# Spectral convolution on one core: GpSimd makes x's low half one group further ahead

**Profile.** One profiled execution on the slowest core, in us unless ns is written; L12 is line 12 of the kernel. 1 busy time (PEld: TensorE's weight loads), 2 busy tenths in 40 slices (PEclk: granted clock), 3 DMA queues, 4 the chain that ended last, 5 costly groups with the idle time before them and its releaser, 6 DMA issues.

```text
span 2503.6 us, 54169 instructions
## 1 busy us (share of the span) xinstructions
PE 2345.0 (94%) x19465; PEld 1396.3 (56%) x19465; DVE 2173.8 (87%) x4098; ACT 2379.4 (95%) x5127; POOL 2080.1 (83%) x2052
## 2 busy tenths in 40 slices
PE   6999999999999999999999999999999999999995
PEld 4455555555555555555555555555555555555553
DVE  5789888888888888888888888888888888888885
ACT  7999999999999999999999999999999999999983
POOL 6988888888888888888888888888888888888862
PEclk8999999999999999999999999999999999999998
DMA  5255555555555555555555555555555555555546
GB/s 140 77 168 158 173 166 164 176 157 175 165 165 175 158 175 163 167 173 158 176 162 168 171 159 177 160 169 170 160 177 159 171 168 161 177 158 173 144 118 176
DMA packets 800312, 407.01 MB, mean 163 GB/s; under 512 B 12464, under 2 KB 800048, under 8 KB 800048
## 3 DMA queue, kind: packets, MB, share of 16 engines
q1 hardware_dynamic: 800048, 403.56, 54.6%
HBM read 269.29 MB, written 134.22 MB: 161 GB/s over the span
## 4 chain that ended last, share of the span: by engine, by line
POOL 33%; PE 25%; ACT 17%; DVE 16%; issue 8%; DMA 0%; SPq 0%; ACTq 0%
POOL f L454 12%; POOL xlo L446 11%; POOL f6lo L471 10%; DVE f7lo L399 7%; PE ps L203 6%; ACT over L318 6%; ACT under L320 5%; DVE over L386 5%; PE ps L242 5%; PE ps L231 5%; PE ps L228 5%; PE ps L229 5%; ACT ps L317 4%; DVE over L393 4%; POOL f6hi L464 1%
## 5 line engine op out<-in xcount | busy, mean ns | idle before, releaser
L454 POOL TENSOR_TENSOR f<-over,under 128x512 f32<-128x512 f32 x512 | 652.1, 1274 | 368.7 <-DVE over L393 368.7
L228 PE MATMUL ps<-wTlo,f2hi 128*128 128x512 f16 x2048 | 776.6, 379 | 8.7 <-DVE f2lo L378 8.6
L229 PE MATMUL ps<-wThi,f2hi 128*128 128x512 f16 x2048 | 776.6, 379 | 0.0
L386 DVE SCALAR_TENSOR_TENSOR over<-ps,vt,over 128x256 f32<-128x256 f32 x1024 | 495.0, 483 | 279.6 <-ACT under L320 259.4
L231 PE MATMUL ps<-wThi,f2lo 128*128 128x512 f16 x2048 | 609.6, 379 | 0.0
L446 POOL TENSOR_TENSOR xlo<-xin,xhi 128x512 f16<-128x512 f32 x512 | 594.4, 1162 | 10.8 <-ACT xhi L295 10.8
L471 POOL TENSOR_TENSOR f6lo<-f,f6hi 128x512 f16<-128x512 f32 x512 | 594.4, 1161 | 0.1
L320 ACT ACTIVATE under<-ps,neg_vt 128x256 f32<-128x256 f32 x1024 | 583.2, 570 | 0.0
L318 ACT ACTIVATE over<-ps,neg_vt,vt 128x256 f32<-128x256 f32 x1024 | 576.3, 563 | 0.0
L317 ACT ACTIVATE ps<-ps,vt 128x256 f32<-128x256 f32 x1024 | 463.6, 453 | 73.9 <-PE ps L231 57.5
L393 DVE SCALAR_TENSOR_TENSOR over<-ps,neg_vt,over 128x256 f32<-128x256 f32 x1024 | 486.3, 475 | 0.7
(11 more groups left out here) (33 smaller groups left out, 3635.9 us busy)
## 6 DMA issues: line engine op xcount, KB each, us to landing
xin<-in_x_dram SPq DMA_DIRECT2D x256, 512.0 KB, 4.3
xy<-in_x_dram SPq DMA_DIRECT2D x256, 512.0 KB, 6.4
out_dram<-xy SPq DMA_DIRECT2D x256, 512.0 KB, 5.4
under<-in_W_dram SPq DMA_DIRECT2D x2, 256.0 KB, 3.0
h<-in_h_outer_dram SPq DMA_DIRECT2D x1, 64.0 KB, 1.7
ident<-in_eye_dram SPq DMA_DIRECT2D x1, 64.0 KB, 5.5
h<-in_h_inner_dram SPq DMA_DIRECT2D x1, 64.0 KB, 4.0
h32q<-in_h_outer_dram SPq DMA_DIRECT2D x4, 16.0 KB, 3.1
```

Of the source, the lines that this page charges most:

```text
L228: nc.tensor.matmul(bank, f2hi[:, n % 2, k, half, :], wTlo[:, half, :], start=(half == 0), stop=False)
L229: nc.tensor.matmul(bank, f2hi[:, n % 2, k, half, :], wThi[:, half, :], start=False, stop=False)
L386: nc.vector.scalar_tensor_tensor(over[:, n % FR, k, :], ps[:, S3[r % 4], 0:C], vt[:, 1, 0, at:at + 1], over[:, n % FR, k, :], ALU.max, ALU ...
L454: nc.gpsimd.tensor_tensor(f6[:, n % 2, :, :].rearrange("i k o -> i (k o)"), over[:, n % FR, :, :].rearrange("i k o -> i (k o)"), under[:, ...
```

**Old kernel.**

| | before |
|---|---|
| median time | 2503.91 us |
| the profiled execution: its own time, its span | 2505.37 us, 2503.6 us |
| ScalarE (ACT) busy | 2379.4 us, 95% |
| TensorE (PE) busy | 2345.0 us, 94% |
| VectorE (DVE) busy | 2173.8 us, 87% |
| GpSimd (POOL) busy | 2080.1 us, 83% |
| mean granted TensorE clock | 0.992 of full |
| memory traffic over the span | 161 GB/s |

**Task.**

```python
f1 = jnp.einsum('bchw,wk->bchk', x, H)
f2 = jnp.einsum('bchw,hk->bckw', f1, H)
f3 = v[:, None, None, :, :] * f2[None]
f4 = jnp.einsum('poc,pbchw->pbohw', W, f3)             # P = 2, 256 x 256 channels
f5 = jnp.sign(f4) * jnp.maximum(jnp.abs(f4) - T[:, None, None, :, :], 0.0)
f6 = f5.sum(axis=0)
f7 = jnp.einsum('bchw,wk->bchk', f6, H) / n
f8 = jnp.einsum('bchw,hk->bckw', f7, H) / n
return f8 + x
```

**Change tried.**

`AT_X_LO` is how many groups ahead of its own turn GpSimd makes `xlo`. It goes from 19 to 20, the distance at which ScalarE makes `xhi`. The place of `x_lo` in GpSimd's turn, after `f6_hi`, stays, and so does the total of instructions; one more `x_lo` is done before the main loop.

```diff
     AT_1, AT_2, AT_4, AT_5 = G + 1, 1, -(G + 2), -(G + 3)
-    AT_X_HI, AT_X_LO = AT_1 + 3, AT_1 + 2
+    AT_X_HI, AT_X_LO = AT_1 + 3, AT_1 + 3
```

**After the run.** The edit saved 3.9% of the run time.

| | before | after |
|---|---|---|
| median time | 2503.92 us | 2405.63 us (2404.05 to 2408.38) |
| ratio to before | | 0.9608, 95% interval 0.9591 to 0.9624 |
| the profiled execution's span | 2503.6 us | 2406.6 us |

The kernel is 98 us faster. The forecast had the direction and the released loop right, and sized the gain at 55 us.

The account below looks back on a forecast made before the run. The prediction took a two-group loop through xlo, about 4.75 us per group, to bound the kernel, with ScalarE next. Taking 55 us of ScalarE's 57.5 us wait gave 2504 - 55 = 2449 us, between 2441 and 2472.

Parts of the forecast that it names:

- the released loop: Two-group chain of waits from one GpSimd xlo to the next: 9.50 us, about 4.75 us per group; predicted to stop binding.
- That the change releases this loop and gives GpSimd no new wait: xlo one group further ahead gives the loop three groups, 3.2 us each; ScalarE makes xhi well before GpSimd needs it.
- That ScalarE then sets the pace: After the change the busiest engine binds: ScalarE at 4.63 us per group, above TensorE's about 4.37 us without its wait.
- That ScalarE needs 4.63 us per group: ScalarE's own pace in the steady part, taken as 4.75 x 0.976 = 4.63 us per group.
- the forecast of 55 us: Gain taken from ScalarE's wait for step 3, 57.5 us at most; 55 of it counted.
- That ScalarE's work, at 95% busy, was not yet the limit before: Before the change the two-group xlo loop binds; ScalarE, busy 390.36 of 400 us in the steady part, binds only next.
- The rival, a loop of the same length that passes through f2lo,: TensorE, VectorE and ScalarE already loop at 4.75 us per group, so time stays 2504 us; chance within 0.2%: 0.05.

**Why the prediction was right about the loop and wrong about its size.**

The main cause: the kernel before was held by a loop of dependences over two groups, 9.50 us long, so 4.75 us per group, and not by any engine's work. GpSimd made `xlo` last in its turn, after the wait for VectorE's adds; step 1 two groups later needed it; steps 1, 4 and 3, the thresholds and the adds then led back to GpSimd. Two runs show it. A copy of 0.55 us added to GpSimd's part of the loop made the lap over two groups 10.05 us long and cost 139 us, half of the copy for each of 512 groups. Half of ScalarE's `xhi` cast taken away, work outside the loop, left the kernel before at 2503.42 us. The rival, that the earlier `xlo` helps by freeing `xin` sooner for its loads, had at most 8.5 us to gain, all that ScalarE waited for those loads before. Making `xlo` first in GpSimd's turn at the old distance took 2405.17 us, but it puts GpSimd's instructions into the very order of the changed kernel, so it is a repeat and no second proof.

- **That the change releases this loop and gives GpSimd no new wait** was right. TensorE's weight loads waited 193.7 us for `xlo` before and 8.1 us after, and GpSimd's `xlo` waited 10.8 us for `xhi` in both.
- **That ScalarE then sets the pace** was right, but only as one of two. With a matmul left out of each half of step 3, the time was 2392.48 us: ScalarE goes at 4.53 us per group, its records lengthen, and TensorE waits for what comes of them. With half of ScalarE's `xhi` cast left out, it was 2398.67 us: a loop of one group, through step 4, step 3, the thresholds and `f7lo`, holds at 4.51 us. With both left out it was 2297.25 us, 4.32 us per group, which shows that each of them was a limit.
- **That ScalarE needs 4.63 us per group** (4.75 us times its busy share of 0.976) is the step that failed. It needs 4.53 us. The busy share counts the tail of a record, which the next record overlaps when there is no wait: one threshold instruction (L318) is 0.56 us long, but the next (L320) starts 0.45 us after it. When ScalarE waits, that tail is counted as busy and hides a part of the wait. From the start of `f7hi` to the start of the next threshold the kernel before took 0.81 us and 0.67 us in alternate turns, against 0.54 us after: 0.20 us lost per group, of which the idle column showed 0.09 us. From 400 to 2000 us this spacing is 0.74 us on average before and 0.54 us after, and the other nine spacings of ScalarE's ten instructions agree within 0.01 us. Over some 490 steady groups 0.20 us make the 98 us; the forecast of 55 us had taken only the visible waiting, 57.5 us. With the measured 4.53 us the sum is 2504 - 490 x (4.74 - 4.53) = about 2401 us. The trace of the kernel before gave nine of the ten spacings without a wait, about 4.01 us together, but the tenth hardly ever.
- **That ScalarE's work, at 95% busy, was not yet the limit before** was taken for granted and holds: shortening its cast of `xhi` by half in the kernel before took 10 us of its busy time out of 400 us and left the kernel at 2503.42 us, against 2505.92 us for the kernel before, measured beside it.
- **The rival, a loop of the same length that passes through f2lo,** fell: nothing else stood at 4.75 us. A loop of its kind exists, but through `f7lo`, and at 4.51 us it lies just below ScalarE's own pace. It cost the change at most the 13 us that less of step 3 gave back, yet it takes nearly all of the next gain on ScalarE's side.

The Trainium skill, page "ScalarE: Activation LUTs", section "What ACT_TABLE_LOAD costs", says that ACTIVATEs that follow each other overlap by about 93 ns. The trace agrees in kind and gives somewhat more here: 0.56 - 0.45 = 0.11 us in the kernel before. The page "Perfetto Trace Analysis" of the Trainium skill, section "Identifying the Most-Contended Engine", takes the share of busy time of VectorE, ScalarE and GpSimd as a fair measure of how close they are to their limit. This case differs: in the steady part ScalarE was 97.6% busy and could still go 4.74 / 4.53, or 4.6%, faster. The measurement decides.

**What to carry to other kernels.**

When a chain of waits repeats every k groups and returns to the same instruction, its length divided by k is the pace; work outside it is free, and moving a producer out of it is worth as much as making it faster. One more group of distance with the producer last in the turn, and the old distance with it first in the turn, can be one and the same program: write out the order of instructions of both before one is taken as a test of the other. To say what comes next, take the sum of an engine's spacings from start to start where it doesn't wait, not its busy time: on an engine whose records overlap, the busy share hides short waits. Then walk once round each remaining loop and add up its length, since two limits within a per cent of each other must be cut together.

**What the runs showed of the hardware that was not expected.**

The length of a ScalarE record is no measure of its work, but its end counts. The same threshold instruction on 128x256 elements was 0.56 us long in the kernel before, 0.58 us in the changed one and 0.79 us in the run with less of step 3, and the next one started 0.45 us later each time. The added length is a real delay for others: in that last run VectorE started at 1213.86 us, 0.03 us after the end of an `under` record of 0.80 us. So 0.22 us taken out of step 3 came back as ScalarE's longer records, and the loop through `f7lo` still took 4.53 us. With ScalarE's `xhi` cast halved as well, `under` was 0.59 us long and the loop took 4.32 us. That the records lengthen while ScalarE's own pace is the slower limit fits these runs; what happens inside the engine meanwhile was not tried.
